# Second cross attention: who splits the keys into bf16 parts

## The chip, the cores and the metric

The kernel runs on one core of one Trainium2 chip. The metric is the device time of one execution in microseconds. Before the change the median of three runs is 2297.7 us (2290.66 to 2303.75).

## The reference

The network has two layers on x, 32 batches of 56 queries with 128 channels. Each layer is a cross attention over 1500 context tokens per batch with 16 heads of 8 channels, then a feed-forward part; both are gated with tanh. The first layer's cross attention takes a mask, the second's does not:

```python
x = x + jnp.tanh(g_xattn[0]) * _L0_xattn_ref(_layernorm(x), ctx_1024, ctx_1024, mask_BxSxS2_if1, ...)
x = x + jnp.tanh(g_ffn[0]) * _L0_ffn_ref(_layernorm(x), ...)
x = x + jnp.tanh(g_xattn[1]) * _L1_xattn_ref(_layernorm(x), ctx_1024, ctx_1024, ...)
x = x + jnp.tanh(g_ffn[1]) * _L1_ffn_ref(_layernorm(x), ...)

def _L1_xattn_ref(q, k, v, ...):
    kh = (k @ Wk.T + bk).reshape(B, Nkv, H, D).transpose(0, 2, 1, 3)
    attn = jax.nn.softmax(jnp.einsum('bhqd,bhkd->bhqk', qh, kh) * scale, axis=-1)
    out = jnp.einsum('bhqk,bhkd->bhqd', attn, vh)
```

## The kernel before, in words

The program runs its stages one after the other; `xattn_phase` builds both cross attentions, the first with `masked` true, the second with it false. A cross attention goes through the 32 batches, in pairs that a hardware loop repeats, with the first and the last pair written out. Its order is written by hand, engine by engine, and held together by semaphores that count.

**Splitting the keys.** Queries and keys are multiplied in bf16, so that f32 accuracy needs three bf16 parts of each. The 1500 keys of a batch come in three thirds (`SB` = 3) of 500 columns. For each third TensorE multiplies the context by the key weights into the PSUM bank `m0_ps` (`keys`, L518); ScalarE copies it with the bias into `kpart`, part 0, in bf16 (`take_keys`, L739); VectorE subtracts that part from the bank again and leaves the rest in f32 in `krest` (`rest_of_keys`, L868); GpSimd casts the rest to bf16, part 1 (L471), and writes what is left over as part 2 (`split_keys`, L473). `krest` has one buffer for each third, `kpart` two slots, for even and odd batches.

**Packing.** When all three thirds are split, SyncE issues twelve transfers (`pack_keys`, L408) that move the parts from `kpart` into `kpack`, the layout in which a matmul takes two heads at a time: six for half 0 (the first four pairs of heads) and, after a wait for the previous batch's last use of that space, six for half 1. TensorE's first score matmul of a batch (`row_scores`, L565, step 0) waits for half 0, that of step 4 for half 1. `kpack` has two slots too.

**A batch on each engine.** A batch has eight steps `t`, one for each pair of heads. In a step TensorE makes scores with the queries as rows in three thirds (L565), whose maxima VectorE takes (L845, two PSUM banks by turns), and scores with the keys as rows for a pair five steps back (L588), of which ScalarE takes the exponentials (L729, L731), and weighs the values of a pair six steps back (L604). The keys of the *next* batch are made at the same time: `keys` stands in steps 0, 1 and 2 of TensorE, with a wait that the bank has been read, `take_keys` in the same steps of ScalarE, `rest_of_keys` between the second and the third maximum of those steps on VectorE. In step 4 ScalarE also issues the load of the context for the batch after next (`load_context`, 750 KB, on its own queue). The first batch's keys are split before the loop.

Of the kernel before, what the change touches and what calls it, by code (L numbers as in the profile page):

```python
# [22 lines left out]
C = 128  # L23
# [229 lines left out]
def xattn_phase(nc, res, w, now, mask, ph):  # L253
# [15 lines left out]
    with ExitStack() as ctx:  # L269
# [52 lines left out]
        ctx_dma = [sem("ctx_dma0"), sem("ctx_dma1")]  # L322
        k_done = sem("k_done")
        k0_ready = sem("k0_ready")
        krest_ready = sem("krest_ready")
        k1_ready = sem("k1_ready")
        k2_ready = sem("k2_ready")
# [32 lines left out]
            nmax0_ready = sem("nmax0_ready")  # L360
        block = ctx.enter_context(nc.Block())
        SETUPS = 5 + masked

        def query_bank(n):

# [88 lines left out]
        @block.gpsimd  # L454
        def _(pool):
            pool.memset(ones[:, :], 1.0).then_inc(set_up, 1)
            pool.memset(zero[:, :], 0.0).then_inc(set_up, 1)
            pool.memset(qpack[:, :, :, :, :], 0.0).then_inc(set_up, 1)
            if masked:
                pool.memset(maskb[:, :, :].bitcast(F32), 0.0).then_inc(set_up, 1)  # L460
            pool.memset(vx[:, :, :, :, 2 * DH:32], 0.0).then_inc(set_up, 1)
            pool.wait_ge(set_up, SETUPS - 1)
            pool.memset(vx[:, :, :, :, 2 * DH:2 * DH + 1], 1.0).then_inc(set_up, 1)
            pool.wait_ge(set_up, SETUPS)

            def split_keys(b, s):

                for u in range(SB):
                    cols = slice(u * SW, (u + 1) * SW)
                    pool.wait_ge(krest_ready, SB * b + u + 1)  # L470
                    pool.tensor_tensor(kpart[:, s, 1, cols], krest[:, u, :], zero[:, 0:1].to_broadcast([C, SW]), ALU.add).then_inc(k1_ready, 1)  # L471
                    pool.wait_ge(k1_ready, SB * b + u + 1)
                    pool.tensor_tensor(kpart[:, s, 2, cols], krest[:, u, :], kpart[:, s, 1, cols], ALU.subtract).then_inc(k2_ready, 1)  # L473

            def make_mask(i, s, early_one):
                if not early_one:
                    pool.wait_ge(mask_ready, 2 * i + s)
                pool.wait_ge(mask_dma[s], 32 * (i + 1))
                pool.tensor_tensor(pool_carrier[:, 0:1], zero[:, :], zero[:, :], ALU.add)
                pool.tensor_scalar(maskb[:, s, :].bitcast(F32), maskb[:, s, :], 0.0, MASKED, ALU.is_equal, ALU.mult).then_inc(mask_ready, 1)  # L480

            def make_pen0(b):
                if not (isinstance(b, int) and b == 0):
                    pool.wait_ge(pen_ready, b)
                pool.wait_ge(maskT_dma, 16 * (b + 1))
                pool.tensor_tensor(pool_carrier[:, 1:2], zero[:, :], zero[:, :], ALU.add)
                pool.tensor_scalar(pen0[:, :, :], maskT[:, :, :], 0.0, MASKED, ALU.is_equal, ALU.mult).then_inc(pen0_ready, 1)

            def make_pen(b, s, free):
                pool.wait_ge(live_ready, b + 1)  # L490
                if free is not None:
                    pool.wait_ge(t_done, free)
                pool.tensor_tensor(pen[:, s, :, :], pen0[:, :, :], live[:, :].unsqueeze(1).to_broadcast([C, KCH, T]), ALU.mult).then_inc(pen_ready, 1)

            def batch(i, s, first, last):
                b = 2 * i + s
                if not last:
                    split_keys(b + 1, 1 - s)
                    if masked:
                        pool.wait_ge(mpart_ready, 2 * b + 1)  # L500
                        make_pen(b + 1, 1 - s, None if first else 2 * PAIRS * b)
                        make_mask(i + s, 1 - s, False)
                        if not (isinstance(i, int) and i == B // 2 - 1):
                            make_pen0(b + 2)

            if masked:
                make_pen0(0)
            split_keys(0, 0)
            if masked:
                make_mask(0, 0, True)  # L510
                make_pen(0, 0, None)
                make_pen0(1)
            over_batches(pool, batch)

        @block.tensor
        def _(pe):
# [104 lines left out]
            def batch(i, s, first, last):  # L621
                b = 2 * i + s
                for t in range(PAIRS):
                    row_scores(i, s, t, 0, first)

                    if t == 0 and not last:
                        if not first:
                            pe.wait_ge(ctx_dma[1 - s], 16 * (i + s))
                        if b:
                            pe.wait_ge(mT_ready, 4 * b - 2)  # L630
                        keys(1 - s, 0)
                    if t == 1 and not last:
                        pe.wait_ge(krest_ready, SB * (b + 1) + 1)
                        keys(1 - s, 1)
                    if t == 2 and not last:
                        pe.wait_ge(krest_ready, SB * (b + 1) + 2)
                        keys(1 - s, 2)
                    if t == 3:
                        pe.wait_ge(v_ready, SB * b + 1)
                        values(s, 1)  # L640
                    if t == 4:
                        pe.wait_ge(v_ready, SB * b + 2)
                        values(s, 2)
                    if t == 5 and not last:
                        pe.wait_ge(v_ready, SB * b + 3)
                        place_queries(b + 1)
                    if t >= 5:
                        key_scores(b, s, t - 5, (0, 1), first)
                    elif not first:
                        key_scores(b - 1, 1 - s, t + PAIRS - 5, (0, 1), False)  # L650
                    row_scores(i, s, t, 1, first)
                    if t >= 5:
                        key_scores(b, s, t - 5, (2,), first)
                    elif not first:
                        key_scores(b - 1, 1 - s, t + PAIRS - 5, (2,), False)

                    if t == 6 and not first:
                        if last:
                            pe.wait_ge(v_ready, SB * b + 3)
                        else:  # L660
                            pe.wait_ge(qpack_ready, 2 * b + 4)
                        select(b - 1)

                    if t >= 6:
                        weigh(b, s, t - 6, first)
                    elif not first:
                        weigh(b - 1, 1 - s, t + PAIRS - 6, False)
                    row_scores(i, s, t, 2, first)

                    if t == 0 and not first:  # L670
                        if b > 1:
                            pe.wait_ge(out_taken, b - 1)
                        turn_maxima(b - 1, 1)
                    if t == 1:
                        if not first:
                            pe.wait_ge(mT_ready, 4 * b)
                        values(s, 0)
                    if t == 3 and masked and not last:
                        pe.wait_ge(krest_ready, SB * (b + 1) + 3)
                        sum_penalties(b + 1)  # L680
                    if t == 4:
                        if last:
                            pe.wait_ge(mT_ready, 4 * b - 2)
                        elif masked:
                            pe.wait_ge(qlive_ready, b + 2)
                        else:
                            pe.wait_ge(krest_ready, SB * (b + 1) + 3)
                        turn_maxima(b, 0)
                    if t == 7 and not first:
                        project(b - 1)  # L690
# [3 lines left out]
                pe.matmul(query_bank(n), wq[:, :], XN[:, n * W:(n + 1) * W], start=True, stop=True).then_inc(q_done, 1)  # L694
            for u in range(SB):
                if u:
                    pe.wait_ge(krest_ready, u)
                keys(0, u)
            pe.wait_ge(q2_ready, N)
            pe.wait_ge(set_up, SETUPS)  # L700
            for bank in (sT_ps[:, 0, :], sT_ps[:, 1, :], sT_ps[:, 2, :], m1_ps[:, :]):
                pe.matmul(bank, qpack[:, 0, 0, :, :].rearrange("x h q -> x (h q)"), ones[:, 0:512], start=True, stop=True)
            pe.wait_ge(krest_ready, SB)
            if masked:
                sum_penalties(0)
            place_queries(0)
# [16 lines left out]
        def _(act):  # L723
# [9 lines left out]
            def take_keys(b, s, u, packed):  # L733

                act.wait_ge(k_done, SB * b + u + 1)
                if u == 0 and packed is not None:
                    for half in range(2):
                        act.wait_ge(kpack_dma[s][half], packed)
                act.activation(kpart[:, s, 0, u * SW:(u + 1) * SW], m0_ps[:, 0:SW], ACT.Identity, bias=bias[:, 1:2]).then_inc(k0_ready, 1)  # L739

            def load_context(b, s):

# [89 lines left out]
        def _(dve):  # L832
# [28 lines left out]
                dve.tensor_tensor(mpart[:, cols, 1], nmax[:, :], mpart[:, cols, 0], ALU.subtract).then_inc(mpart_ready, 1)  # L861

            def rest_of_keys(b, s, u):

                dve.wait_ge(k0_ready, SB * b + u + 1)
                if not (isinstance(b, int) and b == 0):
# [1061 lines left out]
```

## Time and profile before

| what | value |
|---|---|
| median of three runs | 2297.7 us |
| profiled execution | 2297.11 us, span 2295.1 us |
| TensorE matmul (PE) busy | 2113.2 us, 92% |
| VectorE (DVE) busy | 1566.4 us, 68% |
| ScalarE (ACT) busy | 1335.3 us, 58% |
| GpSimd (POOL) busy | 827.4 us, 36% |
| mean rate of the transfers | 108 GB/s |

The span is the time between the first and the last instruction of the profiled execution; its own time is 2.0 us longer. Busy shares are means over stages that differ; the second cross attention lies between about 1305 and 2150 us of the span.

### The profile page before, as it was taken

What the parts mean: (1) busy time and instruction counts of PE and PEld (TensorE: products, weight loads), DVE (VectorE), ACT (ScalarE), POOL (GpSimd) and SP (SyncE); (2) the same over time, 40 slices, a digit from 0 to 9 for tenths busy, and PEclk for the clock granted to TensorE, in tenths of its full rate; (3) what the DMA queues carried; (4) which work ended last, traced back from release to release, by engine and by line L of the source; (5) the groups of instructions that cost most, each with busy time, mean ns of one, the idle gap of its engine ahead of it and who ended that gap; (6) DMA issues with size and microseconds to landing.
All of it is one profiled execution on the core that took longest, in us unless ns stands there. A gap on an engine that the chain in (4) does not pass through costs nothing. (4 is left out here: it accounts for less than half of the span.)

```text
span 2295.1 us, 76576 instructions
## 1 busy us (share of the span) xinstructions
PE 2113.2 (92%) x30372; PEld 1499.5 (65%) x30374; DVE 1566.4 (68%) x4611; ACT 1335.3 (58%) x2314; POOL 827.4 (36%) x697
## 2 busy tenths in 40 slices
PE   4999999999999999979977779999999999999699
PEld 2577767777777777659864347666667767666455
DVE  3777777777777766647744557777777777777567
ACT  2566666666666666632222247767777777777454
POOL 4555555555555555205520222222223223222100
PEclk7999999999999999989977879999999999999889
DMA  5755555555555555310000155445544554554100
GB/s 149 169 146 143 143 141 143 144 145 144 143 143 140 144 138 140 72 34 1 0 18 0 53 137 146 114 109 123 142 115 109 142 130 109 124 140 104 76 8 11
DMA packets 88404, 248.77 MB, mean 108 GB/s; under 512 B 17680, under 2 KB 20152, under 8 KB 87888
## 3 DMA queue, kind: packets, MB, share of 16 engines
q1 hardware_dynamic: 79504, 198.66, 36.0%
q10 hardware_dynamic: 8640, 46.08, 7.0%
q8 instruction: 231, 3.78, 0.7%
q14 instruction: 29, 0.24, 0.0%
HBM read 90.48 MB, written 0.92 MB: 40 GB/s over the span
## 5 line engine op out<-in xcount | busy, mean ns | idle before, releaser
L843 DVE CUSTOM_DVE_ANT_0 p_scratch<-p_row_ps,p_maskb 128x500 f32<-128x500 f32 x768 | 503.2, 674 | 244.4 <-issue 235.0
L845 DVE TENSOR_REDUCE p_mxp<-p_row_ps 128x1 f32<-128x500 f32 x768 | 496.4, 674 | 186.3 <-PE p_row_ps L565 184.3
L588 PEld LDWEIGHTS p_sT_ps<-p_qpack,p_kpack 128*128 128x128 bf16 (+1 forms) x6144 | 440.5, 100 | 223.8 <-issue 57.6
L565 PE MATMUL p_row_ps<-p_kpack,p_qpack 128*128 128x500 bf16 x1536 | 547.9, 381 | 34.6 <-DVE p_mxp L845 14.4
L588 PE MATMUL p_sT_ps<-p_qpack,p_kpack 128*128 128x112 bf16 (+1 forms) x6144 | 548.0, 213 | 14.5 <-ACT p_qpack L761 10.8
L729 ACT ACTIVATE p_pT<-p_sT_ps 128x896 f32<-128x896 f32 x512 | 468.9, 916 | 65.9 <-PE p_sT_ps L588 58.0
L471 POOL TENSOR_TENSOR p_kpart<-p_krest,p_zero 128x500 bf16<-128x500 f32 x192 | 197.0, 1026 | 643.0 <-DVE p_krest L868 642.8
L604 PE MATMUL p_pv_ps<-p_pT,p_vx 128*32 128x112 f32 (+1 forms) x12288 | 405.9, 263 | 8.4 <-issue 7.4
L604 PEld LDWEIGHTS p_pv_ps<-p_pT,p_vx 128*32 128x32 f32 (+1 forms) x12288 | 285.8, 109 | 50.7 <-issue 8.9
L584 PE MATMUL p_sT_ps<-p_pen,identb 128*128 128x448 bf16 (+2 forms) x1024 | 284.3, 306 | 13.2 <-ACT p_qpack L761 10.6
L731 ACT ACTIVATE p_pT<-p_sT_ps 128x448 f32<-128x448 f32 x512 | 278.1, 543 | 0.0
L565 PEld LDWEIGHTS p_row_ps<-p_kpack,p_qpack 128*128 128x128 bf16 x1536 | 134.7, 99 | 154.9 <-issue 65.2
L748 ACT ACTIVATE p_vx<-p_m_ps 128x512 f32<-128x512 f32 x192 | 114.7, 597 | 201.1 <-PE p_m_ps L524 201.1
L473 POOL TENSOR_TENSOR p_kpart<-p_krest,p_kpart 128x500 bf16<-128x500 f32 x192 | 219.2, 1142 | 15.0
L524 PEld LDWEIGHTS p_m_ps<-x_wv,x_ctxT 128*128 128x128 f32 (+1 forms) x1536 | 201.0, 190 | 15.2 <-issue 0.3
L739 ACT ACTIVATE p_kpart<-p_m_ps,x_bias 128x500 bf16<-128x500 f32 x192 | 130.0, 677 | 138.2 <-PE p_m_ps L518 138.2
L518 PE MATMUL p_m_ps<-x_ctxT,x_wk 128*128 128x500 f32 x384 | 199.0, 600 | 8.9 <-DVE p_krest L868 8.8
L524 PE MATMUL p_m_ps<-x_wv,x_ctxT 128*128 128x128 f32 (+1 forms) x1536 | 202.7, 275 | 0.0
L480 POOL TENSOR_SCALAR p_maskb<-p_maskb 128x1500 f32<-128x1500 int32 x32 | 168.2, 5257 | 0.0
L868 DVE SCALAR_TENSOR_TENSOR p_krest<-p_m_ps,x_bias,p_kpart 128x500 f32<-128x500 f32 x192 | 140.5, 732 | 9.5 <-ACT p_kpart L739 9.5
L584 PEld LDWEIGHTS p_sT_ps<-p_pen,identb 128*128 128x128 bf16 (+1 forms) x1024 | 106.5, 104 | 51.7 <-ACT p_qpack L761 28.7
L761 ACT ACTIVATE p_qpack<-p_m_ps 2x224 bf16<-2x224 f32 x256 | 89.0, 348 | 42.6 <-PE p_m_ps L551 39.1
(239 smaller groups left out, 2327.6 us busy)
## 6 DMA issues: line engine op xcount, KB each, us to landing
p_kpack<-p_kpart SPq DMA_DIRECT2D x768, 187.5 KB, 6.3
x_ctxT<-in_ctxT ACTq DMA_DIRECT2D x60, 750.0 KB, 7.4
p_maskb<-in_mask SPq DMA_DIRECT2D x64, 328.1 KB
p_maskT<-in_maskT SPq DMA_DIRECT2D x32, 336.0 KB, 7.0
e_w<-in_w SPq DMA_DIRECT2D x2, 2048.0 KB
x_ctxT<-in_ctxT SPq DMA_DIRECT2D x2, 1500.0 KB
p_kpack<-p_ones SPq DMA_DIRECT2D x8, 375.0 KB
p_qstack<-p_kpack SPq DMA_DIRECT2D x24, 112.0 KB, 2.3
```

The lines of the kernel that those rows point to most:

```text
L471: pool.tensor_tensor(kpart[:, s, 1, cols], krest[:, u, :], zero[:, 0:1].to_broadcast([C, SW]), ALU.add).then_inc(k1_ready, 1)
L473: pool.tensor_tensor(kpart[:, s, 2, cols], krest[:, u, :], kpart[:, s, 1, cols], ALU.subtract).then_inc(k2_ready, 1)
L518: pe.matmul(m0_ps[:, 0:SW], wk[:, :], ctxT[:, s, u * SW:(u + 1) * SW], start=True, stop=True).then_inc(k_done, 1)
L524: mm = pe.matmul(m1_ps[0:m, jj * C:(jj + 1) * C], ctxT[:, s, j * KC:j * KC + m], wv[:, :], start=True, stop=True)
L565: pe.matmul(row_ps[:, (SB * t + k) % 2, 0:SW], qpack[:, s, t, :, :].rearrange("x h q -> x (h q)"), kpack[:, s, t, k * SW:(k + 1) * SW], st ...
L584: pe.matmul(sT_ps[0:m, k, c0:c0 + len(group) * ROWS].rearrange("x (j h q) -> x j h q", h=2, q=T), res["identb"][:, 0:m], pen[:, s, j0:j0 + ...
L588: mm = pe.matmul(sT_ps[0:m, k, c:c + ROWS].rearrange("x (h q) -> x h q", q=T), kpack[:, s, t, j * KC:j * KC + m], qpack[:, s, t, :, 0:T], ...
L604: mm = pe.matmul(pv_ps[32 * g:32 * g + 32, (t % HALF) * ROWS:(t % HALF + 1) * ROWS], vx[0:m, s, j, t, :], pT[0:m, t % 2, j * ROWS:(j + 1) ...
L729: act.activation(pT[:, t % 2, 0:2 * TB * ROWS].rearrange("p (k w) -> p k w", k=2), sT_ps[:, 0:2, 0:TB * ROWS], ACT.Exp).then_inc(p_ready, 1)
L731: act.activation(pT[:, t % 2, 2 * TB * ROWS:], sT_ps[:, 2, 0:TB * ROWS], ACT.Exp).then_inc(p_ready, 1)
L843: dve.tensor_tensor_reduce(scratch[:, turn, :], bank, maskb[:, s, k * SW:(k + 1) * SW].bitcast(F32), 1.0, -3.0e38, ALU.add, ALU.max, mxp[: ...
L845: dve.tensor_reduce(mxp[:, t, k:k + 1], bank, AX.X, ALU.max).then_inc(s_taken, 1)
```

## The change

It touches only the unmasked, second cross attention. ScalarE now copies each third of the keys with the bias into `krest`, in f32. GpSimd makes all three parts from there: it casts `krest` to bf16 (part 0), subtracts that part from `krest` in place, and then does its two operations of before. VectorE's `rest_of_keys` does nothing any more. TensorE's waits for the bank to be read (`keys_taken`) are for ScalarE's copy and no longer for VectorE. ScalarE waits before it writes `krest` until GpSimd has finished the same third of the batch before; the wait for earlier packing, which guarded part 0 of `kpart`, moves from ScalarE to GpSimd.

```diff
+        keys_taken = krest_ready if masked else k0_ready
...
-            def split_keys(b, s):
+            def split_keys(b, s, packed):
 
                 for u in range(SB):
                     cols = slice(u * SW, (u + 1) * SW)
+                    if not masked:
+                        pool.wait_ge(k0_ready, SB * b + u + 1)
+                        if u == 0 and packed is not None:
+                            for half in range(2):
+                                pool.wait_ge(kpack_dma[s][half], packed)
+                        pool.tensor_tensor(kpart[:, s, 0, cols], krest[:, u, :], zero[:, 0:1].to_broadcast([C, SW]), ALU.add).then_inc(kcast_ready, 1)
+                        pool.wait_ge(kcast_ready, SB * b + u + 1)
+                        pool.tensor_tensor(krest[:, u, :], krest[:, u, :], kpart[:, s, 0, cols], ALU.subtract).then_inc(krest_ready, 1)
                     pool.wait_ge(krest_ready, SB * b + u + 1)
...
                     if t == 1 and not last:
-                        pe.wait_ge(krest_ready, SB * (b + 1) + 1)
+                        pe.wait_ge(keys_taken, SB * (b + 1) + 1)
                         keys(1 - s, 1)
...
                 act.wait_ge(k_done, SB * b + u + 1)
-                if u == 0 and packed is not None:
-                    for half in range(2):
-                        act.wait_ge(kpack_dma[s][half], packed)
-                act.activation(kpart[:, s, 0, u * SW:(u + 1) * SW], m0_ps[:, 0:SW], ACT.Identity, bias=bias[:, 1:2]).then_inc(k0_ready, 1)
+                if masked:
...
+                else:
+                    if not (isinstance(b, int) and b == 0):
+                        act.wait_ge(k2_ready, SB * (b - 1) + u + 1)
+                    act.activation(krest[:, u, :], m0_ps[:, 0:SW], ACT.Identity, bias=bias[:, 1:2]).then_inc(k0_ready, 1)
...
             def rest_of_keys(b, s, u):
+                if not masked:
+                    return
```

The other places where TensorE waited for `krest_ready` change in the same way. The next rows are GpSimd's in the loop of the second cross attention, from the loop's start on; `zero` is a column of zeros, so that the addition is a cast, and `k0_ready` is ScalarE's copy. Before, the first third and the start of the second:

```order
L471 TENSOR_TENSOR p_kpart<-p_krest,p_zero 128x500 [waits p2_krest_ready]
L473 TENSOR_TENSOR p_kpart<-p_krest,p_kpart 128x500 [waits p2_k1_ready]
L470 REGISTER_ALU
L471 TENSOR_TENSOR p_kpart<-p_krest,p_zero 128x500 [waits p2_krest_ready]
L473 TENSOR_TENSOR p_kpart<-p_krest,p_kpart 128x500 [waits p2_k1_ready]
```

Of the change, the same place:

```order
L476 REGISTER_ALU [waits p2_k0_ready]
L477 TENSOR_TENSOR p_kpart<-p_krest,p_zero 128x500 [waits p2_kpack_dma11,p2_kpack_dma10]
L479 TENSOR_TENSOR p_krest<-p_krest,p_kpart 128x500 [waits p2_kcast_ready]
L481 TENSOR_TENSOR p_kpart<-p_krest,p_zero 128x500 [waits p2_krest_ready]
L483 TENSOR_TENSOR p_kpart<-p_krest,p_kpart 128x500 [waits p2_k1_ready]
L473 REGISTER_ALU
L477 TENSOR_TENSOR p_kpart<-p_krest,p_zero 128x500 [waits p2_k0_ready]
```

Each third has four operations in the place of two, each waiting for the one before, and the third begins with a wait for ScalarE and no longer for VectorE.

The next rows are VectorE's in the same loop, in step 0 of the first batch of a pair, after the maxima of the batch before have been split; L845 of before is L860 of the change. Before:

```order
L837 REGISTER_ALU
L845 TENSOR_REDUCE p_mxp<-p_row_ps 128x1 [waits p2_s_done]
L865 ISA
L867 ISA [waits p2_k0_ready]
L868 SCALAR_TENSOR_TENSOR p_krest<-p_m_ps,x_bias,p_kpart 128x500 [waits p2_k2_ready]
L837 REGISTER_ALU
L845 TENSOR_REDUCE p_mxp<-p_row_ps 128x1 [waits p2_s_done]
```

Of the change:

```order
L876 TENSOR_TENSOR p_mpart<-p_nmax,p_mpart 128x4 [waits p2_mcast_ready]
L852 REGISTER_ALU
L860 TENSOR_REDUCE p_mxp<-p_row_ps 128x1 [waits p2_s_done]
L852 REGISTER_ALU
L860 TENSOR_REDUCE p_mxp<-p_row_ps 128x1 [waits p2_s_done]
```

Between the second and the third maximum there is nothing left.

## Rows read from the trace of the kernel before

**Rows 1.** The page, part 1: engine, busy us (share of the span), instructions.

```profile
PE 2113.2 (92%) x30372; PEld 1499.5 (65%) x30374; DVE 1566.4 (68%) x4611; ACT 1335.3 (58%) x2314; POOL 827.4 (36%) x697
```

**Rows 2.** Timeline at batch starts, TensorE: start us, us, engine, line, operation [idle before <-releaser].

```profile
1332.79 0.57 PE L565 MATMUL p_row_ps<-p_kpack,p_qpack 128*128 128x500 bf16 x1 [5.45 <-DMA p_kpack<-p_kpart]
...
1613.56 0.37 PE L565 MATMUL p_row_ps<-p_kpack,p_qpack 128*128 128x500 bf16 x1
...
1638.68 0.37 PE L565 MATMUL p_row_ps<-p_kpack,p_qpack 128*128 128x500 bf16 x1 [0.27 <-issue]
...
2089.98 0.37 PE L565 MATMUL p_row_ps<-p_kpack,p_qpack 128*128 128x500 bf16 x1
```

**Rows 3.** Line L408, half 0's last transfer at 1629.3 and 2105.6; timeline of a first one.

```profile
L408 SPq DMA_DIRECT2D p_kpack<-p_kpart x1: 920/920/920, 1629.3 to 1629.3; - x1
...
DMA to landing us min/median/max: 9.3/9.3/9.3
...
2102.46 0.53 SPq L408 DMA_DIRECT2D p_kpack<-p_kpart  x1
...
L408 SPq DMA_DIRECT2D p_kpack<-p_kpart x1: 837/837/837, 2105.6 to 2105.6; - x1
...
DMA to landing us min/median/max: 4.3/4.3/4.3
```

**Rows 4.** Waits from 1350 to 2100: who waited for whom, us, times, longest.

```profile
PEld p_row_ps L565 <- DVE p_mxp L845: 56.0, 237, 0.7
...
PE p_pv_ps L604 <- issue: 6.2, 5, 1.8
...
PE p_row_ps L565 <- DMA p_kpack<-p_kpart: 1.8, 1, 1.8
```

**Rows 5.** Timeline of the batch that starts at 1613.56: the chain to the packing.

```profile
1614.96 0.68 ACT L739 ACTIVATE p_kpart<-p_m_ps,x_bias 128x500 bf16<-128x500 f32 x1 [0.79 <-PE p_m_ps L518]
...
1616.82 1.02 POOL L471 TENSOR_TENSOR p_kpart<-p_krest,p_zero 128x500 bf16<-128x500 f32 x1 [15.49 <-DVE p_krest L868]
...
1617.92 1.14 POOL L473 TENSOR_TENSOR p_kpart<-p_krest,p_kpart 128x500 bf16<-128x500 f32 x1
...
1624.88 1.14 POOL L473 TENSOR_TENSOR p_kpart<-p_krest,p_kpart 128x500 bf16<-128x500 f32 x1
...
1626.05 0.53 SPq L408 DMA_DIRECT2D p_kpack<-p_kpart  x1
...
1628.58 0.35 ACTq L744 DMA_DIRECT2D x_ctxT<-in_ctxT  x1
```

**Rows 6.** Groups by line, shapes, count | busy us, mean ns | idle: VectorE (1332.79 to 2114.66), GpSimd.

```profile
L868 DVE SCALAR_TENSOR_TENSOR p_krest<-p_m_ps,x_bias,p_kpart 128x500 f32<-128x500 f32 x93 | 67.8, 729 | 0.0
...
L1282 POOL TENSOR_TENSOR p_b1x<-p_b1x,p_b1t 96x512 f32<-96x512 f32 x1 | 1.1, 1150 | 0.1
```

**Rows 7.** The page, part 6: transfers by line, count, KB each, us to landing.

```profile
p_kpack<-p_kpart SPq DMA_DIRECT2D x768, 187.5 KB, 6.3
x_ctxT<-in_ctxT ACTq DMA_DIRECT2D x60, 750.0 KB, 7.4
```

**Rows 8.** Transfers from 1631 to 1633; q10 is ScalarE's queue: packets, MB, share.

```profile
DMA packets 73, 0.40 MB, mean 198 GB/s; under 512 B 3, under 2 KB 3, under 8 KB 73
...
q10 hardware_dynamic: 62, 0.37, 86.4%
```

**Rows 9.** Timeline ahead of the first batch: GpSimd and SyncE's queue.

```profile
1311.43 0.42 POOL L463 MEMSET p_vx<- 128x192 f32 x1
...
1325.03 0.59 SPq L408 DMA_DIRECT2D p_kpack<-p_kpart  x1
```

**Rows 10.** Stretches: length, busy us (instructions) of PE, PEld, DVE, ACT, POOL; PEclk, DMA share, GB/s.

```profile
1354.80:1358.20 3.40, 1.61 (x30) 0.97 (x30) 1.94 (x4) 1.35 (x2) 0.00 (x0) 1.00 1.04 229
1358.30:1361.70 3.40, 3.29 (x14) 1.91 (x14) 1.09 (x4) 0.95 (x2) 0.00 (x0) 0.50 0.54 124
...
1700.00:1800.00 100.00, 96.50 (x1622) 70.04 (x1612) 77.43 (x147) 72.97 (x130) 25.91 (x24) 1.00 0.51 125
```

More of the change, by code:

```diff
@@ L324, in xattn_phase @@
         k0_ready = sem("k0_ready")
+        kcast_ready = sem("kcast_ready")
         krest_ready = sem("krest_ready")
@@ L497, in batch @@
                 if not last:
-                    split_keys(b + 1, 1 - s)
+                    split_keys(b + 1, 1 - s, None if first else 16 * SLOTS * (i + s))
                     if masked:
@@ L507, in _ @@
                 make_pen0(0)
-            split_keys(0, 0)
+            split_keys(0, 0, None)
             if masked:
@@ L632, in batch @@
                     if t == 1 and not last:
-                        pe.wait_ge(krest_ready, SB * (b + 1) + 1)
+                        pe.wait_ge(keys_taken, SB * (b + 1) + 1)
                         keys(1 - s, 1)
                     if t == 2 and not last:
-                        pe.wait_ge(krest_ready, SB * (b + 1) + 2)
+                        pe.wait_ge(keys_taken, SB * (b + 1) + 2)
                         keys(1 - s, 2)
@@ L678, in batch @@
                     if t == 3 and masked and not last:
-                        pe.wait_ge(krest_ready, SB * (b + 1) + 3)
+                        pe.wait_ge(keys_taken, SB * (b + 1) + 3)
                         sum_penalties(b + 1)
@@ L686, in batch @@
                         else:
-                            pe.wait_ge(krest_ready, SB * (b + 1) + 3)
+                            pe.wait_ge(keys_taken, SB * (b + 1) + 3)
                         turn_maxima(b, 0)
@@ L696, in _ @@
                 if u:
-                    pe.wait_ge(krest_ready, u)
+                    pe.wait_ge(keys_taken, u)
                 keys(0, u)
@@ L702, in _ @@
                 pe.matmul(bank, qpack[:, 0, 0, :, :].rearrange("x h q -> x (h q)"), ones[:, 0:512], start=True, stop=True)
-            pe.wait_ge(krest_ready, SB)
+            pe.wait_ge(keys_taken, SB)
             if masked:
@@ L735, in take_keys @@
                 act.wait_ge(k_done, SB * b + u + 1)
-                if u == 0 and packed is not None:
-                    for half in range(2):
-                        act.wait_ge(kpack_dma[s][half], packed)
-                act.activation(kpart[:, s, 0, u * SW:(u + 1) * SW], m0_ps[:, 0:SW], ACT.Identity, bias=bias[:, 1:2]).then_inc(k0_ready, 1)
+                if masked:
+                    if u == 0 and packed is not None:
+                        for half in range(2):
+                            act.wait_ge(kpack_dma[s][half], packed)
+                    act.activation(kpart[:, s, 0, u * SW:(u + 1) * SW], m0_ps[:, 0:SW], ACT.Identity, bias=bias[:, 1:2]).then_inc(k0_ready, 1)
+                else:
+                    if not (isinstance(b, int) and b == 0):
+                        act.wait_ge(k2_ready, SB * (b - 1) + u + 1)
+                    act.activation(krest[:, u, :], m0_ps[:, 0:SW], ACT.Identity, bias=bias[:, 1:2]).then_inc(k0_ready, 1)
             def load_context(b, s):
```

## The prediction

> **What bounds the kernel now.** I read the page first: TensorE (PE) is busy for 92% of the span [rows 1]. The change touches only the second cross attention, so next come the stretches of that stage. Its 32 batches run one after the other. The timeline [rows 2] has the first score matmul (L565) of a batch: the first batch starts at 1332.79 us, the one I follow at 1613.56, the next at 1638.68, and the thirty-first at 2089.98. So 30 batches take 757.2 us, 25.24 each. The batch that I follow takes 25.12, and its successor starts after a gap of 0.27 on PE; without that gap it is 24.85. This 24.85 is PE's own order of work, with the waits on other engines inside it.
>
> The reader should see what ended that gap. The row calls it "issue", which means nothing that this view shows. The queue's rows show it: the sixth packing transfer of the first half (L408) is issued at 1629.3 and lands 9.3 us later [rows 3], at 1638.6, and PE starts 0.1 us after. Half 0 of the packed keys therefore comes just in time already. The waits view names the transfer outright once, with 1.8 us [rows 4]. **There is no slack behind the split of the keys.** That is the fact on which everything below rests.
>
> Now the chain that leads to that landing [rows 5], counted from the batch start at 1613.56: ScalarE's first copy ends at 1615.64 (2.08 in), GpSimd's first operation starts at 1616.82, its last begins at 1624.88 and takes 1.14, and SyncE issues the first transfer at 1626.05 (12.5 in). First issue to last landing is 12.5 us. GpSimd idles between the thirds, since each waits for VectorE's L868, and L868 for a key matmul that PE reaches only once per step.
>
> **The change part by part.**
>
> *VectorE* loses three L868 of 0.73 us per batch [rows 6], 2.2 us. TensorE waits for VectorE's maxima for 56.0 us over this stage [rows 4], 237 times, under 0.25 each. Three of a batch's 24 maxima stand behind an L868, so an eighth, about 7 us, is what I would expect back, if PE's order decided. I cost it at nothing: a batch start that waits for a transfer hides it. If that cover went, the saving would be 7 us, and 66 at the very most (30 x 2.2).
>
> *ScalarE* does the same copy in f32 instead of bf16. The trace has no f32 copy of this shape; the bf16 one takes 0.68 [rows 5], and I keep that. Its new wait is for GpSimd to have finished the same third a batch earlier, done well over 10 us before (at most 16.1 us into its batch, as worked out below). What is queued behind it, the exponentials, loses nothing. TensorE's key matmuls now wait for this copy alone, so the second and third come no later than today.
>
> *GpSimd* is the cost. Each third was two operations, 1.02 and 1.14 us; it becomes four. The added cast is the same instruction as L471, 1.02. The added subtraction writes f32; the nearest row is L1282, the same subtraction in place on 512 columns, 1.15 [rows 6]. Between dependent operations lie 0.08 us (1617.84 to 1617.92, rows above). So a third takes 1.02 + 1.15 + 1.02 + 1.14 + 4 x 0.08 = 4.65 us, three take 13.95. PE brings a third every 3 to 4 us, faster than that, so GpSimd now runs without a pause, from 2.08 + 0.08 to 16.1 us after the batch start. **SyncE's first issue moves from 12.5 to 16.1, by 3.6 us.** GpSimd's new wait for earlier packing is for transfers of two batches ago.
>
> A rule speaks against the change here. The Trainium skill (GPSIMD Engine Reference, section 4.1, Engine selection) sends elementwise work to VectorE, GpSimd being about twice as slow for two inputs. Taken from VectorE's 0.73 that would make the subtraction 1.46, the batch 0.9 us longer still, and the total about 28 us more than my sum; L1282's 1.15 decides against it.
>
> *The transfers.* The six of a half carry 187.5 KB each, 1.125 MB; the context for a later batch is another 750 KB on ScalarE's queue [rows 7]. ScalarE issues that context at 1628.58, 15.0 us after the batch start [rows 5], and nothing in the change moves it. Today it comes 2.5 us after the first packing issue and gets in front of the last of them: from 1631 to 1633 the context's queue has 86.4% of the engines, at 198 GB/s altogether [rows 8]. After the change it goes out 1.1 us before the packing. The time from first issue to landing is the unknown. Without a context beside it, in the last pair, it is 7.4 us (2102.46 to 2105.6 + 4.3) [rows 3]: the lower end. Today's 12.5 is the upper end. I take the lower one, plus the context's own time, 750 KB at 198 GB/s = 3.8, less the 1.1 of lead: 10.1, say 10.0. That is the middle of the two ends; I stay there because the bytes that must pass are the same, while the context can no longer overtake.
>
> **The sum.** Start to start becomes 16.1 + 10.0 + 0.1 = 26.2 us, more than PE's 24.85, so the transfer decides in every batch with a context. 30 x 26.2 = 786. TensorE also has stalls for instruction issue in this stage, 6.2 us in five at L604 alone [rows 4]; I let 5 us of such stalls still add. 791 - 757 = +34. Before the first batch GpSimd comes out of its clearing of buffers at 1311.85 (L463) [rows 9]; 13.95 later is 1325.8, against the first packing issue at 1325.03: +1.
>
> The clock: PE will now stand still 1.4 us at each batch start. At the start at 1358.4 PE was busy 1.61 of 3.40 us, and in the next stretch the granted clock was 0.50, its lower level of 1.2 GHz; PE was then busy 3.29 of 3.40 [rows 10], so a fall costs at most 1.7. I let one start in ten do this: 3 x 1.7 = +5. [...] The row shows a fall with PE half busy, so I keep the 5.
>
> 34 + 1 + 5 = +40. The profiled execution took 2297.1 us, 0.6 under the median of 2297.7. **2297.1 + 40 gives 2338 us**, +1.7%.
>
> **The rivals.** A measurement of this kernel can tell about 0.5%, 11.5 us, from no change.
>
> *Faster.* The point is a landing within 24.85 - 16.2 = 8.6 us of the first issue. Then PE's order decides, the gaps at the starts go (30 x 0.39 = 12 us) and VectorE's 7 come back: 2297 - 19 = 2278. For it speaks the 7.4 without a context; against it that the context now goes first, and took nearly all engines for 2 us. 0.06.
>
> *No change to tell.* A landing of 8.6 to 9.2, if packing and context share the engines evenly and the context is the one that is late: 24.9 to 25.4 per batch, about 2300. 0.08.
>
> *Slow landing.* It stays at today's 12.5: 28.7 per batch, 75 us more than the forecast: 2413. Against it: much of today's delay is the context overtaking, which can't add once it has gone first. 0.08.
>
> *The clock falls at most starts.* 15 to 30 falls of up to 1.7 us: 2333 + 26 to 51, 2359 to 2384. For it the row cited; against it that smaller gaps left the granted clock at 1.00, its upper level of 2.4 GHz, as in the 100 us from 1700 on [rows 10]. 0.12.
>
> My forecast, with its own range of 2318 to 2358 (landing 9.5 to 10.7), has 0.66.
>
> **How the numbers follow.** Slower: 0.66 + 0.12 + 0.08 = 0.86; same 0.08; faster 0.06. The range of 2312 to 2378 holds the forecast and most of the clock rival, and leaves out the faster case, the slow landing and most of no change.
>
> **What would show it.** Right: GpSimd's four operations back to back for 14 us per batch; SyncE's first packing issue 16 us after L565; TensorE's wait at L565 for the packed keys in nearly all batches, 1 to 2 us each; 26.2 us from start to start; VectorE with 2.2 us less work and more idle. Wrong: no such wait at the starts, batches of 25 us or less; or GpSimd operations well off 1.0 to 1.15 us; or a first half that lands outside 9 to 11 us after the first issue.

## The result, and the profile after

The changed kernel takes 2321.6 us in the median of six runs, against 2298.4 for the kernel before; the ratio is 1.0105 with an interval of 1.0086 to 1.0124, so it is 20 to 28 us slower. The profiled execution's span went from 2295.1 to 2320.8 us, by 25.7.

Where these 25.7 lie follows from four points of the two timelines. The second cross attention begins 1.6 us later already (its first matmul is at 1307.33 instead of 1305.69); the change has no part in that, and a second execution of the changed kernel has its first matmul there at 1303.30. From there to the first batch it takes 1.65 us more. From the first batch's start to the thirty-first's it takes 780.0 instead of 757.2, 22.8 more. The rest is 0.4 shorter.

The page, part 1, of the changed kernel: engine, busy us (share), instructions.

```profile
PE 2118.8 (91%) x30374; PEld 1501.9 (65%) x30374; DVE 1520.4 (66%) x4515; ACT 1336.2 (58%) x2314; POOL 1032.5 (44%) x889
```

Against [rows 1], VectorE is busy for 46 us less and has 96 instructions fewer (L868 is gone from this stage); GpSimd is busy for 205 us more, with 192 instructions more. Neither says anything about the time; the batch starts do. The timeline of the changed kernel at the starts of the second, the twelfth, the thirteenth and the thirty-first batch (L575 is L565 of before):

```profile
1360.34 0.58 PE L575 MATMUL p_row_ps<-p_kpack,p_qpack 128*128 128x500 bf16 x1 [2.13 <-DMA p_kpack<-p_kpart]
...
1620.49 0.37 PE L575 MATMUL p_row_ps<-p_kpack,p_qpack 128*128 128x500 bf16 x1 [0.79 <-issue]
...
1645.63 0.37 PE L575 MATMUL p_row_ps<-p_kpack,p_qpack 128*128 128x500 bf16 x1 [0.29 <-issue]
...
2116.04 0.37 PE L575 MATMUL p_row_ps<-p_kpack,p_qpack 128*128 128x500 bf16 x1 [0.91 <-issue]
```

From the second start to the thirty-first, 29 batches take 755.7 us, 26.06 each; it was 25.23 ([rows 10] have the second start of before in their second stretch, at 1358.41; the thirty-first stands in [rows 2]). A gap now stands ahead of almost every start. The chain that makes it, in the batch that starts at 1620.49, to be held against [rows 5]:

```profile
1621.74 0.68 ACT L754 ACTIVATE p_krest<-p_m_ps,x_bias 128x500 f32<-128x500 f32 x1 [1.60 <-PE p_m_ps L528]
1622.64 1.02 POOL L477 TENSOR_TENSOR p_kpart<-p_krest,p_zero 128x500 bf16<-128x500 f32 x1 [11.98 <-ACT p_krest L754]
1623.74 1.13 POOL L479 TENSOR_TENSOR p_krest<-p_krest,p_kpart 128x500 f32<-128x500 f32 x1
1624.95 1.02 POOL L481 TENSOR_TENSOR p_kpart<-p_krest,p_zero 128x500 bf16<-128x500 f32 x1
1626.05 1.14 POOL L483 TENSOR_TENSOR p_kpart<-p_krest,p_kpart 128x500 bf16<-128x500 f32 x1
...
1635.07 1.16 POOL L483 TENSOR_TENSOR p_kpart<-p_krest,p_kpart 128x500 bf16<-128x500 f32 x1
1635.51 0.34 ACTq L759 DMA_DIRECT2D x_ctxT<-in_ctxT  x1
1636.25 0.53 SPq L410 DMA_DIRECT2D p_kpack<-p_kpart  x1
```

GpSimd works without a pause from 1622.64 to 1636.23. SyncE's first packing issue comes 15.76 us into the batch; it was 12.49. The context load on ScalarE's queue is where it was, 15.0 in, and now goes out 0.74 us *ahead* of the packing. Half 0's sixth transfer, by its line in the changed kernel (the issue, and the time to landing):

```profile
L410 SPq DMA_DIRECT2D p_kpack<-p_kpart x1: 973/973/973, 1640.7 to 1640.7; - x1
...
DMA to landing us min/median/max: 4.8/4.8/4.8
```

It lands at 1645.54, and TensorE starts at 1645.63. In the trace all 29 starts from the third batch's to the thirty-first's follow a landing by 0.09 us; in the kernel before 7 of 29 did. The thirty-second start, whose batch has no context load beside the packing, doesn't wait, and its period is 24.68 us, which is TensorE's own time.

The waits of the changed kernel from 1360 to 2130:

```profile
POOL p_kpart L477 <- ACT p_krest L754: 371.7, 30, 15.2
...
PEld p_row_ps L575 <- DVE p_mxp L860: 55.1, 235, 0.6
...
PE p_row_ps L575 <- issue: 28.6, 28, 2.8
```

The third row is the wait for the packed keys: the view calls it "issue" as it did in [rows 2], but it stands ahead of L575 alone and 28 times. It was 2.1 us in six. The second row stood at 56.0 [rows 4]: TensorE waits for VectorE's maxima as long as ever.

### The profile page after: what moved, and what is told of

Read it like the earlier page. It is cut to its first block and busy times, and to the rows that moved or that the text cites. A ratio compares the mean times of both kernels' runs of the same rounds, so it can differ in the third digit from the quotient of the medians.

```text
span 2320.8 us, 76548 instructions
## 1 busy us (share of the span) xinstructions
PE 2118.8 (91%) x30374; PEld 1501.9 (65%) x30374; DVE 1520.4 (66%) x4515; ACT 1336.2 (58%) x2314; POOL 1032.5 (44%) x889
## 5 line engine op out<-in xcount | busy, mean ns | idle before, releaser
L860 DVE TENSOR_REDUCE p_mxp<-p_row_ps 128x1 f32<-128x500 f32 x768 | 498.7, 675 | 258.6 <-PE p_row_ps L575 258.1
L575 PE MATMUL p_row_ps<-p_kpack,p_qpack 128*128 128x500 bf16 x1536 | 548.6, 382 | 65.9 <-issue 28.6
L598 PE MATMUL p_sT_ps<-p_qpack,p_kpack 128*128 128x112 bf16 (+1 forms) x6144 | 549.4, 213 | 13.3 <-ACT p_qpack L776 10.1
L594 PE MATMUL p_sT_ps<-p_pen,identb 128*128 128x448 bf16 (+2 forms) x1024 | 284.4, 306 | 12.3 <-ACT p_qpack L776 10.7
L477 POOL TENSOR_TENSOR p_kpart<-p_krest,p_zero 128x500 bf16<-128x500 f32 x96 | 98.4, 1025 | 382.6 <-ACT p_krest L754 382.5
L575 PEld LDWEIGHTS p_row_ps<-p_kpack,p_qpack 128*128 128x128 bf16 x1536 | 133.3, 98 | 188.0 <-issue 99.4
L481 POOL TENSOR_TENSOR p_kpart<-p_krest,p_zero 128x500 bf16<-128x500 f32 x192 | 197.0, 1026 | 74.3 <-DVE p_krest L885 66.8
L754 ACT ACTIVATE p_krest<-p_m_ps,x_bias 128x500 f32<-128x500 f32 x96 | 65.0, 678 | 104.5 <-PE p_m_ps L528 104.5
```

Source lines behind the costliest of these rows:

```text
L575: pe.matmul(row_ps[:, (SB * t + k) % 2, 0:SW], qpack[:, s, t, :, :].rearrange("x h q -> x (h q)"), kpack[:, s, t, k * SW:(k + 1) * SW], st ...
L594: pe.matmul(sT_ps[0:m, k, c0:c0 + len(group) * ROWS].rearrange("x (j h q) -> x j h q", h=2, q=T), res["identb"][:, 0:m], pen[:, s, j0:j0 + ...
L598: mm = pe.matmul(sT_ps[0:m, k, c:c + ROWS].rearrange("x (h q) -> x h q", q=T), kpack[:, s, t, j * KC:j * KC + m], qpack[:, s, t, :, 0:T], ...
L860: dve.tensor_reduce(mxp[:, t, k:k + 1], bank, AX.X, ALU.max).then_inc(s_taken, 1)
```

## Experiments

Starts and landings below are read from each run's trace; "lands at" is half 0's last landing, counted from the start of the batch in which it is packed, the median of the 29 batches. "Period" is the mean of the same 29. "Falls" counts how often in them the granted clock dropped to 0.50. Each ratio is against executions of the kernel before that ran beside that row's kernel (medians of 2295.7 us for the padded kernel, the two with early packing and the one whose ScalarE makes part 0; 2293.0 for the next four rows; 2298.3 for the last two), so compare rows by ratio and period rather than by their times.

| kernel | us, median | ratio to before (interval) | first packing issue | lands at | period | falls |
|---|---|---|---|---|---|---|
| before | 2298.4 | | 12.5 | 24.5 | 25.23 | 2 |
| changed | 2321.6 | 1.0105 (1.0086 to 1.0124) | 15.8 | 25.7 | 26.06 | 4 |
| before, GpSimd padded | 2311.0 | 1.0062 (1.0041 to 1.0083) | 16.9 | 25.6 | 25.77 | 2 |
| changed, early packing | 2281.8 | 0.9942 (0.9921 to 0.9963) | 12.2 | 23.0 | 24.75 | 0 |
| before, early packing | 2284.7 | 0.9957 (0.9941 to 0.9973) | 8.9 | 16.3 | 24.77 | 0 |
| changed, ScalarE makes part 0 | 2298.4 | 1.0020 (1.0004 to 1.0036) | 13.4 | 24.8 | 25.35 | 1 |
| changed, no context loads | 2281.8 | 0.9952 (0.9935 to 0.9968) | 15.8 | 23.5 | 24.74 | 1 |
| before, no context loads | 2281.0 | 0.9950 (0.9934 to 0.9967) | 12.5 | 20.3 | 24.69 | 0 |
| changed, a cast per third more | 2371.1 | 1.0336 (1.0319 to 1.0353) | 19.1 | 27.3 | 27.40 | 11 |
| changed, context two steps later | 2439.2 | 1.0619 (1.0582 to 1.0655) | 20.3 | 28.4 | 30.19 | 26 |
| changed, a cast per batch more | 2312.8 | 1.0064 (1.0044 to 1.0084) | 16.9 | 25.5 | 25.62 | 1 |
| changed, again beside it | 2321.8 | 1.0113 (1.0093 to 1.0134) | 15.8 | 25.6 | 25.90 | 4 |

**Is it GpSimd's lateness and nothing else?** The kernel before, with two operations more per third on GpSimd:

```diff
                     pool.wait_ge(krest_ready, SB * b + u + 1)
+                    if not masked:
+                        pool.tensor_tensor(padb[:, :], krest[:, u, :], zero[:, 0:1].to_broadcast([C, SW]), ALU.add).then_inc(pad_ready, 1)
+                        pool.wait_ge(pad_ready, 2 * (SB * b + u) + 1)
+                        pool.tensor_tensor(padf[:, :], krest[:, u, :], padb[:, :], ALU.subtract).then_inc(pad_ready, 1)
+                        pool.wait_ge(pad_ready, 2 * (SB * b + u) + 2)
```

> The kernel before, VectorE still forming the rest of the keys, with two extra GpSimd operations per third whose results nobody reads (the cast and the subtraction that the change adds, ahead of the two that count). Theory P, late packing: only the time at which GpSimd ends matters. The first packing issue comes about 16.8 us after the batch start (a third starts after VectorE, 3.2 us in, and takes 4.5), 1 us later than in the changed kernel, so it is as slow as the change or up to 30 us slower: 2322 to 2350 us. Rival A, the slowdown comes from ScalarE's f32 copy or TensorE's new waits: none of these is here, so it stays at the 2298 us of before.

It became slower, 2311.0, without any of the change's edits on ScalarE, TensorE or VectorE: rival A falls. But it missed the band of theory P from below. The first issue came at 16.9 as forecast, 1.1 us later than in the changed kernel, and half 0 landed *no later* (25.6 against 25.7). A landing of fixed length after the issue is therefore wrong; that led to the theory Q of later runs. That it slowed by less than the change is no sign of ScalarE or TensorE: the changed kernel with its own first issue moved to 16.9 (the last experiment but one) has nearly the same period, 25.62 against 25.77 here.

**Early packing.** SyncE need not wait for all parts. Three of half 0's six transfers move part 0, two part 1, one part 2:

```diff
+            def pack_early(s, count):
+                for part, ready in ((0, kcast_ready), (1, k1_ready), (2, k2_ready)):
+                    sp.wait_ge(ready, count)
+                    for x in PACK_ORDER:
+                        if K_PART[x - 2] == part:
+                            sp.dma_start(kpack[x:C:8, s, 0:HALF, :], kpart[0:C // 2, s, part, :]).then_inc(kpack_dma[s][0], 16)
...
-                    sp.wait_ge(k2_ready, SB * (b + 2))
-                    pack_keys(1 - s, 0)
+                    if masked:
+                        sp.wait_ge(k2_ready, SB * (b + 2))
+                        pack_keys(1 - s, 0)
+                    else:
+                        pack_early(1 - s, SB * (b + 2))
```

The same edit of the kernel before waits for `k0_ready` in place of `kcast_ready`; both also pack the first batch's half 0 so.

> The changed kernel, but SyncE issues half 0's packing transfers part by part: the three of part 0 when GpSimd's casts to part 0 are done, the two of part 1 after part 1, the one of part 2 last. Theory P: part 0 is there 12.2 us after the batch start and half 0 lands by 22 to 23.5, ahead of TensorE's own 24.7; no wait for packed keys at the batch starts, 24.7 per batch, 2280 to 2290 us. Rival B, the transfers as a whole (packing and context together) limit the batch: the landing stays at 25 to 26 us and the time at 2315 to 2322. Rival V, VectorE's saved 2.2 us per batch counts as soon as nothing hides it: 7 to 20 us faster than the kernel before with the same early packing.

> The kernel before with half 0's packing transfers issued part by part in the same way (part 0 after ScalarE's third copy, 9 us after the batch start). Theory P: half 0 lands by 20 us, the small waits at batch starts go, 24.7 per batch instead of 25.24: 2280 to 2288 us, and the same as the changed kernel with early packing within 5 us. Rival V: 7 to 20 us slower than the changed kernel with early packing, since VectorE still forms the rest of the keys here. Rival B: no gain, 2298.

Both came out as P had it: 2281.8 and 2284.7 us, faster than either kernel, with periods of 24.75 and 24.77. The waits of the changed kernel with early packing, from 1355 to 2095:

```profile
PEld p_row_ps L588 <- DVE p_mxp L873: 56.6, 240, 0.6
...
PEld p_row_ps L588 <- issue: 10.5, 61, 0.2
...
PE p_pv_ps L627 <- issue: 1.0, 2, 0.6
```

and of the kernel before with early packing, from 1357 to 2098:

```profile
PEld p_row_ps L578 <- DVE p_mxp L858: 56.5, 240, 0.6
...
PEld p_row_ps L578 <- issue: 10.3, 60, 0.2
...
PE p_pv_ps L617 <- issue: 1.2, 2, 0.8
```

Ahead of the score matmuls (L588 and L578 here) no wait that the view calls "issue" is longer than 0.2 us any more, and in neither trace does a start follow a landing. In the kernel before, the waits at the starts were only 2.1 of the 13 us by which its 29 batches grew shorter; 5 more are TensorE's stalls for issue ahead of the weighing of the values (the third row; 6.2 us at L604 in [rows 4]), and the two falls of the clock are gone as well. The first row of each is the answer to rival V: with VectorE's L868 and without it, TensorE waits for the maxima equally long. The two medians are 3 us apart. The spans of the profiled executions differ by 5.5: the second batch starts 2.4 us later with L868 (from the first start to the second it takes 23.63 instead of 21.96, and the first start comes 0.7 later), the 29 steady batches add 0.7, and 2.4 lie behind them, where the two programs are alike.

**A middle dose.** ScalarE writes part 0 as well, so GpSimd has three operations:

```diff
+                    if u == 0 and packed is not None:
+                        for half in range(2):
+                            act.wait_ge(kpack_dma[s][half], packed)
-                    act.activation(krest[:, u, :], m0_ps[:, 0:SW], ACT.Identity, bias=bias[:, 1:2]).then_inc(k0_ready, 1)
+                    act.activation(krest[:, u, :], m0_ps[:, 0:SW], ACT.Identity, bias=bias[:, 1:2]).then_inc(kcast_ready, 1)
+                    act.activation(kpart[:, s, 0, u * SW:(u + 1) * SW], m0_ps[:, 0:SW], ACT.Identity, bias=bias[:, 1:2]).then_inc(k0_ready, 1)
```

> The changed kernel, but ScalarE writes both the f32 copy and the bf16 part 0 of each third, so that GpSimd has three operations per third instead of four. Theory P, as a middle dose: GpSimd ends and packing starts about 13 to 13.6 us after the batch start (12.5 before, 15.8 changed), half 0 lands at 24.7 to 25.5, 2295 to 2308 us. Rival A, ScalarE matters (it gets 2 us more per batch): slower than the changed kernel's 2322.

2298.4 us, first issue at 13.4, landing at 24.8: inside P's band, and three ScalarE copies more per batch, 2 us, cost nothing that can be seen: its ratio is 1.0020 against the changed kernel's 1.0105, so rival A fails.

**What sets the landing.** Both kernels without the context loads of the second cross attention (`load_context` returns at once where nothing is masked, and TensorE's wait for the load is left out):

```diff
             def load_context(b, s):
 
+                if not masked:
+                    return
                 act.wait_ge(v_done, SB * (b - 1))
```

> The changed kernel without the context loads of batches 2 to 31 in the second cross attention: that part of the input isn't read, the keys and values of the first two contexts are made again and again, and all other work is the same. Theory P with one refinement, Q: half 0 lands at the later of two times, first packing issue plus 7.5 us, or context issue (15.0) plus 10.5. Without the context only the first counts: 15.8 + 7.5 = 23.3, ahead of TensorE's 24.7; no waits at batch starts, 24.7 per batch, 2278 to 2288 us. Rival S, GpSimd's lateness alone decides with a landing of 10 us whatever runs beside it: 2322.

> The kernel before without the same context loads. Q: 12.5 + 7.5 = 20, no waits, 24.7 per batch, 2278 to 2288 us, within 5 us of the changed kernel without context loads, so that VectorE's saving shows nothing. Rival V: 7 to 20 us slower than that one.

2281.8 and 2281.0. The changed kernel's packing starts as late as ever, at 15.8, but lands 7.7 us later, at 23.5, and from the third batch on no start waits. So lateness alone does not make the change slower; lateness *beside the context load* does. Rival V fails once more: the two agree. Q is no general rule, though. For the kernel before it gives 15.0 + 10.5 = 25.5, and half 0 lands at 24.5 there; with part 0 made by ScalarE it lands at 24.8. In both the packing goes out ahead of the context; Q describes the kernels in which the context goes first.

**More lateness.** One cast more per third in the changed kernel:

```diff
+                        pool.tensor_tensor(padb[:, :], krest[:, u, :], zero[:, 0:1].to_broadcast([C, SW]), ALU.add).then_inc(pad_ready, 1)
+                        pool.wait_ge(pad_ready, SB * b + u + 1)
                         pool.tensor_tensor(kpart[:, s, 0, cols], krest[:, u, :], zero[:, 0:1].to_broadcast([C, SW]), ALU.add).then_inc(kcast_ready, 1)
```

> The changed kernel with one more GpSimd cast per third whose result nobody reads: packing starts 3.3 us later, 19.1 us after the batch start. Q: the later of 19.1 + 7.5 = 26.6 and 25.5, so about 1 us more per batch than the change: 2345 to 2360 us. Rival S, a landing that stays at 10 us: 29.1 per batch, 2410 to 2425. Rival A, GpSimd doesn't decide: 2322.

2371.1, 11 us above Q's band and 39 below rival S's. The landing came at 27.3 instead of 26.6, and the clock fell at 11 of the 29 starts. Periods after a fall have a mean of 28.07 us, the others 27.00.

**One cast more per batch**, ahead of the last third only, with the changed kernel beside it:

```diff
+                        if u == 2:
+                            pool.tensor_tensor(padb[:, :], krest[:, u, :], zero[:, 0:1].to_broadcast([C, SW]), ALU.add).then_inc(pad_ready, 1)
+                            pool.wait_ge(pad_ready, b + 1)
```

> The changed kernel with one extra GpSimd cast per batch (ahead of the last third), whose result nobody reads: packing starts 1.1 us later, 16.9 us after the batch start. Q: the later of 16.9 + 7.6 = 24.5 and 25.5, so still 25.5: no slower than the changed kernel beside it, within 8 us. Rival S, a landing of fixed length: 1.1 us more per batch, 32 us slower than the changed kernel beside it.

> The changed kernel itself once more, as the neighbour of the run with one extra cast, on the same chip: 2316 to 2324 us, 25.7 to 26.1 per batch.

Useless work on the engine that is late made the kernel 9 us *faster*, 2312.8 against 2321.8; the two intervals don't overlap. Rival S is out by 40 us, and Q's "no slower" holds, though the gain is 1 us over its band. In the profiled executions the 29 batches differ by 8.0 us. The transfers point to why. The changed kernel from 1360 to 2110 (median us to landing last):

```profile
p_kpack<-p_kpart SPq DMA_DIRECT2D x344, 187.5 KB, 4.7
x_ctxT<-in_ctxT ACTq DMA_DIRECT2D x29, 750.0 KB, 5.5
```

and with one cast more per batch, same stretch:

```profile
p_kpack<-p_kpart SPq DMA_DIRECT2D x354, 187.5 KB, 3.9
x_ctxT<-in_ctxT ACTq DMA_DIRECT2D x29, 750.0 KB, 4.9
```

Issued 1.9 us after the context instead of 0.8, the packing seems to collide less with it: both land sooner after their issue, half 0 arrives 0.2 us earlier, and the clock fell once instead of four times. That the fewer falls are a consequence of the shorter waits is an inference.

**Context later.** The load moved from step 4 to step 6 on ScalarE:

```diff
-                    if t == 4:
+                    if t == (4 if masked else 6):
                         if not (isinstance(i, int) and i == B // 2 - 1):
                             load_context(b + 2, s)
+                    if t == 4:
                         take_maxima(b, s, 0)
```

> The changed kernel with the context load issued two steps later on ScalarE (about 21 us after the batch start instead of 15). Q: packing now goes first and half 0 lands at 23.3, so TensorE's wait for packed keys goes; but the context has to be there for the next batch's first key matmul, lands at 26 to 28, and TensorE waits there instead: 2310 to 2345 us. Rival: the context is early enough, 2280 to 2290 us.

2439.2, far above the band. The wait did move, but to a worse place. The waits of this kernel from 1400 to 2150, and the load that is issued at 1621.9:

```profile
PE p_m_ps L528 <- DMA x_ctxT<-in_ctxT: 88.3, 25, 5.9
```

```profile
L759 ACTq DMA_DIRECT2D x_ctxT<-in_ctxT x1: 345/345/345, 1621.9 to 1621.9; - x1
...
DMA to landing us min/median/max: 10.1/10.1/10.1
```

The load now meets half 1's transfers and needs 10.1 us. The first key matmul waits for it, 3.5 us on average, and that delays the very chain that ends in the packing (the first issue moves to 20.3). As the steps are pushed back, the load itself goes out 26.4 us into the batch, the median, and not at the 21 that was expected. The clock fell 26 times in 29 batches.

## Why the prediction was right, and where its sum was too large

The forecast was slower by 40 us; it is 20 to 28. (2297.1 + 40 is 2337, not 2338, and by the sum a landing of 9.5 to 10.7 gives 2323 to 2359, not 2318 to 2358; nothing hangs on either.) The mechanism held: a later last operation on GpSimd, a later landing, a wait at nearly every start. Of the sum, the period without a fall was too large by 0.35 us, and the stalls that it added did not come.

- **No slack behind the split of the keys.** Right: 7 of 29 starts of the kernel before sit on a landing, and delaying GpSimd alone, with nothing else changed, made it slower (2311.0, against 2295.7 beside it).
- **GpSimd's chain, 13.95 us, first issue at 16.1.** 13.6 and 15.76. The subtraction with an f32 result takes 1.135 us over the stage, as L1282's 1.15 said [rows 6]. The Trainium skill (GPSIMD Engine Reference, section 4.1, Engine selection) has GpSimd about twice as slow for operations with two inputs, an estimate of 1.46 from VectorE's 0.73; here it is 1.55 times, and the measurement decides. A third takes 4.51 and not 4.65; most of the difference is that its last operation and the next third's first don't depend on each other and follow without the 0.08. GpSimd's groups of instructions in the changed kernel from 1336 to 2140 (busy us, mean ns of one, idle us ahead):

```profile
L479 POOL TENSOR_TENSOR p_krest<-p_krest,p_kpart 128x500 f32<-128x500 f32 x93 | 105.6, 1135 | 7.3
L477 POOL TENSOR_TENSOR p_kpart<-p_krest,p_zero 128x500 bf16<-128x500 f32 x93 | 94.9, 1021 | 382.5 <-ACT p_krest L754 382.5
```
- **A landing 10.0 us after the first issue.** A mean of 10.07 over the 29, from 8.9 to 11.8. That the size came out is in part luck: with the lead that the trace shows, 0.8 us and not 1.1, the prediction's own sum gives 7.4 + 3.8 - 0.8 = 10.4. That sum is a landing 11.2 us after the context's issue, however late the packing; the runs in which the context goes first show about 10.5 (25.7, 25.6 and 25.5 us into the batch, with the context at 15.0 and the packing at 15.8, 16.9 and 16.9). So 1.1 us of lateness cost nothing there, while 3.3 us cost 1.6, as the packing's own 7.6 to 8 us then came last. The 12.5 that the prediction took for its upper end is one batch's: in the kernel before the 29 run from 10.0 to 13.2, with a mean of 11.7.
- **26.2 us per batch.** This sum held no fall of the clock, and without one the period is 25.85: the packing goes out at 15.80 on average and lands 9.96 later. Over 29 batches that is 10 us less than forecast. The first batch took 24.26, 2 us less; in it the context went out 5 us ahead of the packing.
- **5 us of stalls that still add.** This term failed. TensorE's stalls for issue at L604, 6.2 us in [rows 4], don't appear in the changed kernel: idle time ahead of those matmuls would be listed whether or not a later start takes it in, and the view lists none ahead of a matmul (0.2 us for weight loads); a second execution of the changed kernel has 0.4. They were 1.0 and 1.2 with early packing and none in either kernel without context loads, so they vary with the transfers; what causes them no run shows.
- **5 us for the clock.** About right in size. I expected three falls of up to 1.7 us each; the stage has four, and periods after a fall have a mean of 27.38 us, the others 25.85, so 1.5 each and 6 in all. How much of the 1.5 is the clock's own is not shown: in three of the four batches the first packing issue came 0.8 to 1.1 us later than the usual 15.8, but the transfers were slower too (10.7 us to the landing instead of 9.96). The order of events can be read, though. Ahead of three of the falls half 0 had landed 11.2 to 11.8 us after an issue that was on time; TensorE waited 2.2 to 2.8 us for it, and then the clock fell. After a wait of 2.18 us that ended at 1542.50 it did not. Why those landings were late, no run shows. That falls come with waiting starts is borne out: none or one in the four kernels whose starts don't wait (the one stands at the second start, the only one there that waited), 11 and 26 in the two whose starts or first key matmuls wait longest. The fall at 1725.2 in the changed kernel (columns as in [rows 10]):

```profile
1721.80:1725.20 3.40, 1.16 (x5) 0.51 (x5) 1.28 (x3) 0.31 (x1) 0.00 (x0) 0.99 0.97 226
1725.20:1728.60 3.40, 3.40 (x39) 2.34 (x37) 1.17 (x5) 2.03 (x3) 2.07 (x2) 0.50 0.18 46
```

  TensorE worked for 1.16 of the 3.40 us ahead of it and the clock went to its lower level of 1.2 GHz. So it had done in the kernel before at 1358 [rows 10].
- **1 us ahead of the first batch.** 1.65. GpSimd's operations and VectorE's four L939, which read two tensors from SBUF, ran side by side and slowed each other: 1.40 us for a cast that takes 1.02 elsewhere, and 1.2 us in all for four GpSimd operations. In the kernel before two GpSimd operations ran beside these four, which then took 3.98 instead of 4.93; but there the first packing issue had to wait for SyncE's earlier transfers and not for GpSimd. The timeline of the changed kernel ahead of the first batch:

```profile
1316.79 4.93 DVE L939 TENSOR_TENSOR p_kpack<-UPD,p_kpack 128x448 bf16<-128x448 f32 x4 [3.35 <-ACT p_kpack L831]
...
1318.37 1.40 POOL L477 TENSOR_TENSOR p_kpart<-p_krest,p_zero 128x500 bf16<-128x500 f32 x1
```

  The Trainium skill (GPSIMD Engine Reference, section 1, Specifications) tells of just this contention, for VectorE instructions with two SBUF inputs; here it costs GpSimd 0.26 to 0.38 us per operation.
- **VectorE's saving hidden.** Right, and more than that: I would have paid 7 us for it without cover. With early packing nothing covers it, and it is worth 0.02 us per batch (24.75 against 24.77). The waits for the maxima that I counted on are 0.24 us each on average and up to 0.7 [rows 4], not all under 0.25.

In sum: of the 40, 12 are not there because the periods without a fall and the first batch were shorter, and 5 because the stalls are gone; the falls cost 1 more, and 0.65 more lie ahead of the first batch. That leaves 24.65, where the trace has 22.8 + 1.65 = 24.45. The spans differ by 25.7, since 1.6 more lie ahead of the stage and 0.4 less behind, where the two programs are alike.

## What to carry to other kernels

Before moving work to an engine that is idle most of the time, follow what it hands on: GpSimd was 36% busy, but its last operation started a transfer that landed just as it was needed. Where a transfer is issued only after several parts are ready, try to issue each part's share when that part is ready; here that made both kernels faster than either was (2281.8 and 2284.7 us), and it took one edit on SyncE. And time taken off an engine that another "waits for" 237 times may be worth nothing, as here, until one of those waits is shown to set the end.

## What the runs showed of the hardware that was not expected

- Delaying six transfers by 1.1 us made them land 0.2 us sooner, and the kernel ran 9 us faster. The 750 KB load issued ahead of them then took 4.9 us to land instead of 5.5; that this is the reason was not tested by itself.
- A load of 750 KB takes 4.9 us to land (the median) when it goes out 1.9 us ahead of the packing, and 8.0 when it goes out behind half 0's transfers and meets those of half 1 (10.1 in the load shown).
- In the kernel before and in the changed one TensorE's granted clock fell to its lower level after waits of 1.8 to 2.8 us; in the two stretches shown the engine had been at work for 1.61 and 1.16 of the 3.40 us ahead of the fall. Not every such wait was followed by a fall. Batches after a fall were longer by 1.5 us in the changed kernel and by 1.1 with a cast per third more.
